# Linear attention of a fused network: low weight halves subtracted on GpSimd, turned k copied on ScalarE, a shorter layer norm on VectorE

## The chip, the cores and the metric

The kernel runs on one core of a Trainium2 chip, as one program. The metric is the time on the device in microseconds (us). A core has five engines, each with its own in-order queue: TensorE (PE in the profile; its weight loads are PEld), VectorE (DVE), ScalarE (ACT), GpSimd (POOL) and SyncE (SP), which here issues transfers. They work side by side and wait for each other through semaphores.

## The reference, cut to what matters

The whole network has four pairs of a token mixer and a mixture of experts, on x of shape (16, 64, 16, 16). The change lies in the first mixer, a linear attention with 8 heads of 16 channels, 256 tokens per image and 16 memory columns:

```python
def _L0_conv_ref(x, memory, W_qkv, W_out, b_out, ln_g, ln_b):
    b, c, h, w = x.shape
    n = h * w
    x_ext = concatenate([x.reshape(b, c, n), broadcast(memory)], axis=2)
    q, k, v = split(einsum('oc,bcn->bon', W_qkv, x_ext), 3, axis=1)
    q = softmax(to_heads(q), axis=2) * SCALE
    k = softmax(to_heads(k), axis=3)
    v = to_heads(v)
    context = einsum('bhdn,bhen->bhde', k, v)
    out = einsum('bhde,bhdn->bhen', context, q)[..., :n].reshape(b, HEADS * DIM_HEAD, n)
    y = einsum('oc,bcn->bon', W_out, out) + b_out[None, :, None]
    mean, var = jnp.mean(y, axis=1), jnp.var(y, axis=1)
    return (y - mean) / sqrt(var + EPS) * ln_g[None, :, None] + ln_b[None, :, None]

x = x + _L0_conv_ref(_ln_c(x), ...)
```

The mixture of experts that follows has weights w1 and w3 of 8 experts with 682 hidden channels. The kernel multiplies in pairs of 16-bit halves, so it needs each weight as a high half (the weight times 64, rounded to 16 bits) and a low half (what the rounding left). These halves are made during the linear attention.

## The kernel before

The 16 images are 4096 tokens, in 32 tiles of 128. The linear attention (function `linear_attention`, lines 495 to 790) works through 8 groups of 4 tiles (two images). Every engine has its program written out in the order in which it runs, a group 0, a loop over the others, and a tail; nothing else sets the order.

In a group, TensorE turns the exponentials of k (L637, L639), turns q (L644), multiplies the keys of the next group (L620), the context (L655, L657), half of the next q and v (L628), the mix of context and W_out (L663), the other half of q and v, and y (L671).

VectorE takes the maxima of k (L741, L742) and q (L747), shifts q (L748), centres y of the previous group (`centre`, L709 to L713), normalises q (L754 to L756), copies turned k from PSUM (L760), inverts the sums of k (L763 to L765), and then, while TensorE multiplies, makes the variance of the previous group's y (`variance`, L717, L718), one low half (`split_low(g, 0)`, L733), and the end of its layer norm (`finish`, L724 to L728). Then it masks the context (L773), makes the other low half, and scales the mix (L780).

ScalarE exponentiates k and q (L581, L583, L587), copies v (L590) and the next group's x (L592), makes a high half (`split_high(g, 0)`, L574), copies the turned memory part of k (L595), squares y (L570), copies turned q (L600) and makes the second high half. GpSimd does one operation per group: the power -0.5 of the variance (L687).

SyncE loads the expert weights in 16 chunks of 704 columns into two places of the staging buffer `w_stage` (L553); it waits for the low half of the chunk (semaphore `w_split`) before it overwrites its place. Ahead of the first group the stage's own weights are loaded, ScalarE makes the high half of W_qkv (L562), VectorE the low half (L694), and TensorE's first keys matmul (L620) waits for that.

On VectorE the helper `c.link` puts a semaphore and a wait behind an operation whose result the next one reads.

Of the kernel before, what the change touches and what calls it, by code (L numbers as in the profile page):

```python
# [24 lines left out]
P = 128  # L25
C = 64
# [66 lines left out]
def metaformer(nc, x, ident, wt_rank, selector_d, sort_d, rows_d, slots_d, L0, F0, L1, F1, L2, F2, L3, F3, out):  # L93
    ctx = ExitStack()
    with ctx:
# [399 lines left out]
        def linear_attention():  # L495
# [25 lines left out]
            y_st = sbl("y_st", [P, 4, TPG])  # L521

            mem_ps = sem("l0_mem_ps")
            l0_setup, qvk_low = sem("l0_setup"), sem("l0_qvk_low")
            QVK_HIGH, MEM_KV = 1, 2
            w_high_e = sem("l0_experts_w_high")
            x_copied, k_ps, qv_ps = sem("l0_x_copied"), sem("l0_k_ps"), sem("l0_qv_ps")
# [12 lines left out]
            with nc.Block() as block:  # L540
# [18 lines left out]
                def _(act):  # L559
# [11 lines left out]

                    def split_high(g, n):
                        act.wait_ge(w_loaded[n], g * 32 + 32)
                        nc.scalar.activation(w16[:, 0, bass.ds(g * (2 * CHUNK0) + n * CHUNK0, CHUNK0)],  # L574
                                             w_stage[:, n * CHUNK0:(n + 1) * CHUNK0], ACT.Copy,
                                             scale=WEIGHT_SCALE).then_inc(w_high_e, 1)

                    def group(g, first=False, last_group=False):
                        act.wait_ge(k_max, g + 1)
                        for b in range(2):  # L580
                            nc.scalar.activation(k_exp[:, b, 0:N], kp[:, b, :], ACT.Exp, scale=UNSCALE,  # L581
                                                 bias=nk_max[:, b, 1:2], accum_out=k_sum[:, b, 0:1])
                            last = nc.scalar.activation(k_exp[:, b, N:], k_mem[:, :], ACT.Exp,  # L583
                                                        bias=nk_max[:, b, 1:2], accum_out=k_sum[:, b, 1:2])
                        last.then_inc(k_exped, 1)
                        act.wait_ge(q_shifted, g + 1)
                        nc.scalar.activation(q_tok[:, :, :, :], q_tok[:, :, :, :], ACT.Exp,  # L587
                                             scale=UNSCALE).then_inc(q_exped, 1)
                        act.wait_ge(qv_ps, g + 1)
                        nc.scalar.activation(v_tok[:, :, :], v_ps, ACT.Copy, scale=UNSCALE).then_inc(v_copied, 1)  # L590
                        if not last_group:
                            nc.scalar.copy(x_grp[:, :], x16[:, bass.ds((g + 1) * GTOK, GTOK)]).then_inc(x_copied, 1)  # L592
                        split_high(g, 0)
                        act.wait_ge(kt_ps, g + 1)
                        nc.scalar.copy(kt_mem[:, :, :], ps[0:MEM, 4, 0:2 * HID0].rearrange(  # L595
                            "p (b d) -> p b d", b=2)).then_inc(ktm_copied, 1)
                        if not first:
                            square(g - 1)
                        act.wait_ge(qt_ps, g + 1)
                        nc.scalar.copy(q_ch[:, :], ps[:, 7, :]).then_inc(qt_copied, 1)  # L600
                        split_high(g, 1)
# [80 lines left out]

                @block.gpsimd
                def _(pool):
                    with pool.Fori(0, GROUPS) as g:
                        pool.wait_ge(y_var, g + 1)
                        nc.gpsimd.tensor_tensor(y_st[:, 3, :], y_st[:, 2, :],  # L687
                                                neg_half[:, :].broadcast_to((P, TPG)), ALU.pow).then_inc(y_rstd, 1)

                @block.vector  # L690
                def _(dve):
# [3 lines left out]
                                                   ALU.mult, ALU.subtract).then_inc(qvk_low, 1)  # L695
                    dve.wait_ge(l0_setup, MEM_KV)
                    c.link(nc.vector.tensor_reduce(nk_mem[:, :], k_mem[:, :], AX.X, ALU.max, negate=True))
                    y, y2 = y_tok[:, 0, :, :], y_tok[:, 1, :, :]

                    def wide4(v, n=C):  # L700
# [5 lines left out]
                    def centre(g):  # L706
# [2 lines left out]
                        c.link(nc.vector.tensor_tensor(y, ps[:, 6, 256:512].rearrange("p (t c) -> p t c", t=TPG),  # L709
                                                       rows(0), ALU.add))  # L710
                        c.link(nc.vector.tensor_reduce(y_st[:, 0, :], y, AX.X, ALU.add, negate=True))
                        c.link(nc.vector.tensor_scalar(y_st[:, 0, :], y_st[:, 0, :], 1.0 / C, None, ALU.mult))
                        nc.vector.tensor_tensor(y, y, wide4(y_st[:, 0, :]), ALU.add).then_inc(y_sq_in, 1)  # L713

                    def variance(g):
                        dve.wait_ge(y_sq, g + 1)
# [4 lines left out]
                    def finish(g):  # L721

                        dve.wait_ge(y_rstd, g + 1)
                        c.link(nc.vector.tensor_tensor(y, y, wide4(y_st[:, 3, :]), ALU.mult))  # L724
                        c.link(nc.vector.tensor_tensor(y, y, rows(1), ALU.mult))
                        c.link(nc.vector.tensor_tensor(y, y, rows(2), ALU.add))
                        xg = x_tok[:, bass.ds(g * TPG, TPG), :]
                        c.link(nc.vector.tensor_tensor(xg, xg, y, ALU.add))  # L728

                    def split_low(g, n):  # L730
                        dve.wait_ge(w_high_e, 2 * g + (n + 1))
                        col = g * (2 * CHUNK0) + n * CHUNK0
                        nc.vector.scalar_tensor_tensor(w16[:, 1, bass.ds(col, CHUNK0)],  # L733
                                                       w_stage[:, n * CHUNK0:(n + 1) * CHUNK0], WEIGHT_SCALE,
                                                       w16[:, 0, bass.ds(col, CHUNK0)], ALU.mult,
                                                       ALU.subtract).then_inc(w_split, 1)

                    def group(g, first=False):
                        dve.wait_ge(k_ps, g + 1)
# [11 lines left out]
                        if not first:  # L751
# [4 lines left out]
                        nc.vector.tensor_tensor(q_tok[:, :, :, :], q_tok[:, :, :, :],  # L756
                                                q_st[:, 1, :, :].unsqueeze(3).broadcast_to((P, TPG, HEADS0, DH0)),
                                                ALU.mult).then_inc(q_ready, 1)
                        dve.wait_ge(kt_ps, g + 1)
                        nc.vector.tensor_copy(kt[:, :, :], ps[:, 3, :].rearrange(  # L760
                            "p (t d) -> p t d", t=TPG)).then_inc(kt_copied, 1)

                        c.link(nc.vector.tensor_tensor(k_inv[:, :], k_sum[:, :, 0], k_sum[:, :, 1], ALU.add))  # L763
                        c.link(nc.vector.reciprocal(k_inv[:, :], k_inv[:, :]))
                        c.link(nc.vector.tensor_scalar(k_inv[:, :], k_inv[:, :], DH0 ** -0.5, None, ALU.mult))  # L765
                        if not first:
                            variance(g - 1)
                        split_low(g, 0)
                        if not first:
                            finish(g - 1)  # L770
                        dve.wait_ge(ctx_ps, g + 1)
# [2 lines left out]
                                                ps[:, 5, 0:2 * P].rearrange("p (b d) -> p b d", b=2),  # L774
                                                head_mask[:, :].unsqueeze(1).broadcast_to((P, 2, HID0)),
                                                ALU.mult).then_inc(ctx_ready, 1)
                        split_low(g, 1)
                        dve.wait_ge(mix_ps, g + 1)
                        for b in range(2):
                            last = nc.vector.tensor_scalar(mix[:, b, :], ps[:, 6, b * C:(b + 1) * C],  # L780
                                                           k_inv[:, b:b + 1], None, ALU.mult)
                        last.then_inc(mix_ready, 1)

                    group(0, first=True)
                    with dve.Fori(1, GROUPS) as g:
                        c.loop(g, 15, start=1)
                        group(g)
                    c.end(GROUPS - 1)
                    for part in (centre, variance, finish):
# [1987 lines left out]
```

## Time and profile before

| | |
|---|---|
| runs | 1174.88 us median of 3 (1171.37 to 1176.23) |
| profiled execution | 1168.96 us, its span 1167.0 us |
| busy in the span | PE 899.4, PEld 588.7, DVE 748.2, ACT 632.9, POOL 261.4 us |
| mean granted TensorE clock | 0.835 of 2.4 GHz |
| the linear attention | from about 27 to 148 us of the span |

The rows below come from the profiled execution. Times in a timeline count from the start of the span. Behind an instruction stands, in brackets, how long its engine was idle before it and what released it.

### The profile page before, as it was taken

The numbers are of one execution on the slowest core, as the hardware profiler recorded it, in microseconds if no ns is written. First come the engines' busy times: TensorE is split into PE (matmuls) and PEld (weight loads), VectorE is DVE, ScalarE is ACT, GpSimd is POOL, SyncE is SP. The second block draws the span as 40 slices with busy tenths as digits, with TensorE's granted clock in tenths as the row PEclk, the third lists the DMA queues.
The fourth block names the chain that finished last, engine by engine and source line by source line (L and its number), as shares of the span: only waits on it lengthen the run. The fifth ranks groups of instructions, "written<-read, shape, count | busy, mean of one in ns | idle before, by whom it ended". The sixth has DMA issues, their size and how long they took to land. (4 is left out here: it accounts for less than half of the span.)

```text
span 1167.0 us, 21857 instructions
## 1 busy us (share of the span) xinstructions
PE 899.4 (77%) x6760; PEld 588.7 (50%) x6760; DVE 748.2 (64%) x1971; ACT 632.9 (54%) x1286; POOL 261.4 (22%) x272
## 2 busy tenths in 40 slices
PE   4688714599999953668888875997776999968297
PEld 2576511399999943546666652343442333325142
DVE  6588779644444426878888867777685444445754
ACT  4434320144444434578888854875755777746163
POOL 2000020377777743000000001012130000015100
PEclk9556555599999976559999996999796999989599
DMA  3222042011111120001011100000200000000000
GB/s 112 61 60 63 26 67 57 12 26 26 24 25 24 25 83 13 37 10 56 36 54 52 38 17 12 1 0 1 56 1 2 1 0 0 0 11 11 1 0 37
DMA packets 25266, 33.07 MB, mean 28 GB/s; under 512 B 11376, under 2 KB 14422, under 8 KB 24814
## 3 DMA queue, kind: packets, MB, share of 16 engines
q1 hardware_dynamic: 20206, 27.50, 8.1%
q0 software_dynamic: 4992, 4.67, 2.1%
q8 instruction: 41, 0.67, 0.2%
q14 instruction: 27, 0.22, 0.1%
HBM read 19.31 MB, written 4.91 MB: 21 GB/s over the span
## 5 line engine op out<-in xcount | busy, mean ns | idle before, releaser
L1044 ACT ACTIVATE hid_stage<-ps,b_col_sb 128x512 f32<-128x512 f32 x192 | 122.8, 684 | 47.0 <-PE ps L985 46.8
L1673 DVE SCALAR_TENSOR_TENSOR routed_hid_stage<-ps,routed_act_stage 128x512 f32<-128x512 f32 (+1 forms) x117 | 70.5, 603 | 112.3 <-ACT routed_act_stage L1457 112.3
L1457 ACT ACTIVATE routed_act_stage<-ps 128x512 f32<-128x512 f32 x117 | 69.9, 597 | 96.1 <-PE ps L1746 96.0
L1756 PE MATMUL ps<-w_sb,routed_hid_stage 128*128 x936 | 117.5, 269 | 0.0
L1746 PE MATMUL ps<-routed_x_stage,w_sb 128*128 128x256 f16 x858 | 114.6, 275 | 0.6 <-ACT routed_x_stage L1465 0.6
L1756 PEld LDWEIGHTS ps<-w_sb,routed_hid_stage 128*128 128x128 f32 x936 | 113.6, 192 | 1.4
L985 PE MATMUL ps<-x_sb,w_sb 128*128 (+1 forms) x384 | 103.6, 388 | 6.1 <-ACT hid_stage L1044 6.1
L1002 PE MATMUL ps<-hid_stage,w_sb 128*64 128x512 f32 x384 | 105.3, 627 | 0.0
L1077 DVE TENSOR_TENSOR gated_stage<-ps,rt_sb 128x512 f32<-128x512 f32 x64 | 44.2, 691 | 86.4 <-PE ps L1017 86.0
L1510 POOL DMA_INDIRECT routed_got_stage<-expert_rows,take_stage x78 | 80.3, 1030 | 81.3 <-DVE give_stage L1650 57.8
L401 POOL TENSOR_TENSOR st_sb<-st_sb,neg_half_sb 128x4 f32 (+1 forms) x32 | 37.5, 1172 | 264.9 <-DVE st_sb L396 264.9
L1746 PEld LDWEIGHTS ps<-routed_x_stage,w_sb 128*128 x858 | 84.2, 104 | 9.1 <-issue 0.9
L1518 POOL DMA_INDIRECT expert_out<-routed_rows_stage,give_stage x78 | 78.2, 1003 | 25.5 <-issue 22.3
L311 POOL TENSOR_TENSOR st_sb<-st_sb,neg_half_sb 128x16 f32<-128x16 f32 x6 | 17.3, 2901 | 279.3 <-DVE st_sb L245 279.3
L985 PEld LDWEIGHTS ps<-x_sb,w_sb 128*128 128x128 f16 x384 | 34.8, 98 | 57.2 <-ACT hid_stage L1044 33.5
L1084 DVE TENSOR_TENSOR x_tok_sb<-x_tok_sb,gated_stage 128x256 f32 (+1 forms) x128 | 54.4, 425 | 6.9 <-DVE gated_stage L1077 0.8
L2188 DVE CUSTOM_DVE_ANT_0 sq_sb<-ps,rel_bias_sb 128x256 f32<-128x256 f32 x128 | 47.6, 420 | 16.2 <-PE ps L2086 13.1
L2169 ACT COPY w_stage_sb<-ps 128x512 f32<-128x512 f32 x64 | 37.4, 585 | 33.9 <-PE ps L2108 33.9
L2164 ACT ACTIVATE sq_sb<-sq_sb,nmax_stage 128x256 f32<-128x256 f32 x128 | 54.5, 500 | 0.3 <-DVE nmax_stage L2188 0.3
L2164 ACT ACTIVATE xn_tok_sb<-xn_tok_sb,nmax_stage 128x256 f32<-128x256 f32 x128 | 54.6, 501 | 0.0
L337 PE MATMUL ps<-idn_sb,xn_tok_sb 128*64 128x128 f32 x96 | 18.3, 380 | 45.9 <-DVE xn_tok_sb L253 45.9
L1017 PEld LDWEIGHTS ps<-idn_sb,y_sb_stage 128*128 128x128 f32 x256 | 26.8, 140 | 52.6 <-issue 49.5
(382 smaller groups left out, 1898.1 us busy)
## 6 DMA issues: line engine op xcount, KB each, us to landing
w_stage_sb<-f_w SPq DMA_DIRECT2D x32, 176.0 KB, 3.1
x_sb<-w_sb SPq DMA_DIRECT2D x16, 256.0 KB, 2.4
rt_sb<-vals_stage SPq DMA_DIRECT2D x16, 256.0 KB, 2.3
rel_bias_sb<-bias_bands SPq DMA_DIRECT2D x16, 128.0 KB
w_stage_sb<-f_w SPq DMA_DIRECT2D x14, 128.0 KB, 3.0
w_sb<-f_w SPq DMA_DIRECT2D x1, 1536.0 KB
routed_got_stage<-expert_rows,take_stage POOLq DMA_INDIRECT x78, 2.6
expert_out<-routed_rows_stage,give_stage POOLq DMA_INDIRECT x78, 2.2
```

The source lines that it names most:

```text
L985: last = nc.tensor.matmul(ps[:, n % H_BANKS, :], w16[:, part, col:col + P], xg, start=(part == 0), stop=(part == 1))
L1002: last = nc.tensor.matmul(ps[half * C:(half + 1) * C, Y + p % 2, :], w2[:, at_w2:at_w2 + C], hid[:, (n - 1 + half) % RING, :], start=(m == 0),
L1044: nc.scalar.activation(hid[:, n % RING, :], ps[:, n % H_BANKS, :], func, bias=b1_col[:, b:b + 1], scale=UNSCALE).then_inc(h_act, 1)
L1084: nc.vector.tensor_tensor(xg, xg, gated[:, :, half, :], ALU.add).then_inc(added, 1)
L1457: nc.scalar.activation(act_h[:, n, :], ps[:, H1 + (q + n) % 2, :], ACT.Silu, scale=UNSCALE).then_inc(h_act, 1)
L1510: nc.gpsimd.indirect_dma_start(out=got[:, b % GOT, h, :], out_offset=None, in_=rows_d[:, :], in_offset=bass.IndirectOffsetOnAxis(ap=take[: ...
L1518: nc.gpsimd.indirect_dma_start(out=slots_d[:, :], out_offset=bass.IndirectOffsetOnAxis(ap=give[:, 2 * b + h:2 * b + h + 1], axis=0), in_=y ...
L1673: last = nc.vector.scalar_tensor_tensor(hid[:, q % 2, n, 0:full], ps[:, H3 + (q + n) % 2, 0:full], UNSCALE, act_h[:, n, 0:full], ALU.mult, ...
L1746: last = nc.tensor.matmul(o, w16[:, part, bass.ds(col, P)], xb[:, q % 2, :], start=(part == 0), stop=(part == 1))
L1756: last = nc.tensor.matmul(ps[:, Y + q % 2, h * C:(h + 1) * C], hid[:, q % 2, n, a * BLK + h * P:a * BLK + (h + 1) * P], w2[:, bass.ds(e * ...
L2164: last = nc.scalar.activation(prob[k % RING][:, a, :], prob[k % RING][:, a, :], ACT.Exp, bias=nmax[:, k % RING, a:a + 1], scale=-1.0)
L2188: last = nc.vector.tensor_tensor_reduce(out=prob[k % RING][:, a, :], in0=ps[:, k % SB, a * N:(a + 1) * N], in1=rel_bias[:, nt, hp + 4 * a, ...
```

## The change

- The low half of each expert chunk is no longer made by VectorE but by GpSimd, as a plain subtraction. For that ScalarE first scales the staged chunk in place and then, in a second operation that waits for the first, rounds it into the high half. GpSimd's loop is now: low half 0 of group g, power of group g-1, low half 1 of group g.
- Turned k is copied from PSUM by ScalarE, ahead of the memory part, and the first high half moves behind the two copies.
- The layer norm: the mean's division is folded into the centring, the scaling by the inverse deviation and by ln_g becomes one operation per tile, and ln_b is added once to all of x_tok by GpSimd ahead of the stage; VectorE waits for that (`x_biased`) before its first group.
- The factor DH0 ** -0.5 is folded into the scaling of the mix.

```diff
 def split_high(g, n):
     act.wait_ge(w_loaded[n], g * 32 + 32)
-    nc.scalar.activation(w16[:, 0, bass.ds(g * (2 * CHUNK0) + n * CHUNK0, CHUNK0)],
-                         w_stage[:, n * CHUNK0:(n + 1) * CHUNK0], ACT.Copy,
-                         scale=WEIGHT_SCALE).then_inc(w_high_e, 1)
+    chunk = w_stage[:, n * CHUNK0:(n + 1) * CHUNK0]
+    nc.scalar.activation(chunk, chunk, ACT.Copy, scale=WEIGHT_SCALE).then_inc(w_high_e, 1)
+    act.wait_ge(w_high_e, g * 4 + (2 * n + 1))
+    nc.scalar.copy(w16[:, 0, bass.ds(g * (2 * CHUNK0) + n * CHUNK0, CHUNK0)],
+                   chunk).then_inc(w_high_e, 1)
...
     # ScalarE, in group(g)
-    split_high(g, 0)
     act.wait_ge(kt_ps, g + 1)
+    nc.scalar.copy(kt[:, :, :], ps[:, 3, :].rearrange("p (t d) -> p t d", t=TPG)).then_inc(kt_copied, 1)
     nc.scalar.copy(kt_mem[:, :, :], ...).then_inc(ktm_copied, 1)
+    split_high(g, 0)
...
 # GpSimd
-with pool.Fori(0, GROUPS) as g:
+def power(g):
     pool.wait_ge(y_var, g + 1)
     nc.gpsimd.tensor_tensor(y_st[:, 3, :], y_st[:, 2, :],
                             neg_half[:, :].broadcast_to((P, TPG)), ALU.pow).then_inc(y_rstd, 1)
+
+def split_low(g, n):
+    pool.wait_ge(w_high_e, g * 4 + (2 * n + 2))
+    col = g * (2 * CHUNK0) + n * CHUNK0
+    nc.gpsimd.tensor_tensor(w16[:, 1, bass.ds(col, CHUNK0)],
+                            w_stage[:, n * CHUNK0:(n + 1) * CHUNK0],
+                            w16[:, 0, bass.ds(col, CHUNK0)], ALU.subtract).then_inc(w_split, 1)
+
+pool.wait_ge(loaded["l0"], want["l0"])
+nc.gpsimd.tensor_tensor(x_tok[:, :, :], x_tok[:, :, :],
+                        ln_rows[:, 2, :].unsqueeze(1).broadcast_to((P, NT, C)),
+                        ALU.add).then_inc(x_biased, 1)
+split_low(0, 0)
+split_low(0, 1)
+with pool.Fori(1, GROUPS) as g:
+    split_low(g, 0)
+    power(g - 1)
+    split_low(g, 1)
+power(GROUPS - 1)
...
 # VectorE, ahead of group 0
+dve.wait_ge(x_biased, 1)
...
 # VectorE, centre(g)
-c.link(nc.vector.tensor_scalar(y_st[:, 0, :], y_st[:, 0, :], 1.0 / C, None, ALU.mult))
-nc.vector.tensor_tensor(y, y, wide4(y_st[:, 0, :]), ALU.add).then_inc(y_sq_in, 1)
+nc.vector.scalar_tensor_tensor(y, wide4(y_st[:, 0, :]), 1.0 / C, y, ALU.mult,
+                               ALU.add).then_inc(y_sq_in, 1)
...
 # VectorE, finish(g)
-c.link(nc.vector.tensor_tensor(y, y, wide4(y_st[:, 3, :]), ALU.mult))
-c.link(nc.vector.tensor_tensor(y, y, rows(1), ALU.mult))
-c.link(nc.vector.tensor_tensor(y, y, rows(2), ALU.add))
+for t in range(TPG):
+    last = nc.vector.scalar_tensor_tensor(y[:, t, :], y[:, t, :], y_st[:, 3, t:t + 1],
+                                          ln_rows[:, 1, :], ALU.mult, ALU.mult)
+c.link(last)
 xg = x_tok[:, bass.ds(g * TPG, TPG), :]
 c.link(nc.vector.tensor_tensor(xg, xg, y, ALU.add))
-
-def split_low(g, n):
-    dve.wait_ge(w_high_e, 2 * g + (n + 1))
-    col = g * (2 * CHUNK0) + n * CHUNK0
-    nc.vector.scalar_tensor_tensor(w16[:, 1, bass.ds(col, CHUNK0)],
-                                   w_stage[:, n * CHUNK0:(n + 1) * CHUNK0], WEIGHT_SCALE,
-                                   w16[:, 0, bass.ds(col, CHUNK0)], ALU.mult,
-                                   ALU.subtract).then_inc(w_split, 1)
...
 # VectorE, group(g)
-dve.wait_ge(kt_ps, g + 1)
-nc.vector.tensor_copy(kt[:, :, :], ps[:, 3, :].rearrange(
-    "p (t d) -> p t d", t=TPG)).then_inc(kt_copied, 1)
+dve.wait_ge(k_exped, g + 1)
 c.link(nc.vector.tensor_tensor(k_inv[:, :], k_sum[:, :, 0], k_sum[:, :, 1], ALU.add))
 c.link(nc.vector.reciprocal(k_inv[:, :], k_inv[:, :]))
-c.link(nc.vector.tensor_scalar(k_inv[:, :], k_inv[:, :], DH0 ** -0.5, None, ALU.mult))
 if not first:
     variance(g - 1)
-split_low(g, 0)
 if not first:
     finish(g - 1)
...
-split_low(g, 1)
 dve.wait_ge(mix_ps, g + 1)
 for b in range(2):
     last = nc.vector.tensor_scalar(mix[:, b, :], ps[:, 6, b * C:(b + 1) * C],
-                                   k_inv[:, b:b + 1], None, ALU.mult)
+                                   k_inv[:, b:b + 1], DH0 ** -0.5, ALU.mult, ALU.mult)
```

## Rows read from the trace of the kernel before

**Rows 1.** Windows of one group each: length, busy per engine, granted clock, DMA share, GB/s

```profile
77.40:90.40 13.00, 11.16 (x53) 9.07 (x53) 10.88 (x27) 5.63 (x16) 1.01 (x1) 0.50 0.18 54
90.40:103.00 12.60, 10.23 (x60) 8.04 (x60) 11.72 (x29) 5.81 (x17) 1.01 (x1) 0.69 0.21 60
```

**Rows 2.** Waits from 34 to 148 us: who waited for whom, us, times, longest

```profile
PE ps L644 <- DVE q_tok_stage L756: 11.3, 8, 1.9
...
DVE ctx_t_stage L773 <- PE ps L657: 7.4, 6, 3.5
```

**Rows 3.** Timeline of one group from 76.88: start, duration, engine, line, operation

```profile
76.88 0.69 DVE L741 TENSOR_REDUCE nk_max_stage<-ps 128x2 f32<-128x512 f32 x1
...
77.80 0.47 ACT L581 ACTIVATE k_exp_stage<-ps,nk_max_stage 128x256 f32<-128x256 f32 x1 [6.25 <-DVE nk_max_stage L742]
...
80.29 0.61 ACT L592 COPY x_grp_stage<-x_sb 128x512 f16 x1
...
80.58 0.42 PE L639 MATMUL ps<-idn_sb,k_exp_stage 128*16 128x128 f32 x1
...
81.56 0.69 DVE L756 TENSOR_TENSOR q_tok_stage<-q_tok_stage,q_st_stage 128x512 f32<-128x512 f32 x1
...
87.83 0.42 DVE L773 TENSOR_TENSOR ctx_t_stage<-ps,head_mask_stage 128x256 f32<-128x256 f32 x1 [0.79 <-PE ps L657]
...
90.05 0.69 DVE L741 TENSOR_REDUCE nk_max_stage<-ps 128x2 f32<-128x512 f32 x1
```

**Rows 4.** Groups by form, 34 to 148 us: busy us, mean ns, idle before

```profile
L733 DVE SCALAR_TENSOR_TENSOR w_sb<-w_stage_sb,w_sb 128x704 f32 x14 | 12.7, 905 | 0.6
...
L574 ACT ACTIVATE w_sb<-w_stage_sb 128x704 f32 x12 | 9.5, 794 | 0.0
...
L687 POOL TENSOR_TENSOR y_st_stage<-y_st_stage,neg_half_sb 128x4 f32<-128x4 f32 x8 | 8.1, 1007 | 116.8 <-DVE y_st_stage L718 116.8
...
L724 DVE TENSOR_TENSOR y_tok_stage<-y_tok_stage,y_st_stage 128x256 f32<-128x256 f32 x8 | 3.4, 425 | 1.8 <-POOL y_st_stage L687 1.1
...
L570 ACT ACTIVATE y_tok_stage<-y_tok_stage 128x256 f32<-128x256 f32 x8 | 3.3, 411 | 8.1 <-DVE y_tok_stage L713 8.1
...
L595 ACT COPY kt_mem_stage<-ps 16x256 f32<-16x256 f32 x8 | 2.8, 346 | 0.0
...
L712 DVE TENSOR_SCALAR y_st_stage<-y_st_stage 128x4 f32<-128x4 f32 x8 | 1.4, 170 | 0.3
...
L742 DVE SCALAR_TENSOR_TENSOR nk_max_stage<-nk_max_stage,nk_mem_stage 128x2 f32<-128x2 f32 x8 | 1.3, 161 | 0.3
```

**Rows 5.** Two lines of GpSimd copies in later stages: ns min/median/max

```profile
L414 POOL COPY xn_tok_sb<-xn_group_sb x16: 394/397/625, 749.5 to 1044.5; 128x256 f32 x16
...
L2253 POOL COPY x_two_stage<-xn_ch_sb x8: 604/609/685, 816.7 to 855.7; 64x512 f32<-64x512 f32 x8
```

**Rows 6.** Timeline of the convolution: one VectorE line beside a GpSimd copy, and alone

```profile
1064.90 0.38 POOL L2490 COPY conv_img_stage<-xn_ch_sb 64x240 f32<-64x240 f32 x1
1064.98 0.57 DVE L457 SCALAR_TENSOR_TENSOR xn_tok_sb<-st_sb,x_tok_sb 128x256 f32<-128x256 f32 x1
...
1069.46 0.43 DVE L457 SCALAR_TENSOR_TENSOR xn_tok_sb<-st_sb,x_tok_sb 128x256 f32<-128x256 f32 x1
```

**Rows 7.** Timeline ahead of the first group

```profile
34.31 0.52 ACT L562 ACTIVATE qvk_stage<-qvk_w_stage 128x384 f16<-128x384 f32 x1 [7.51 <-DMA ln_rows_stage<-l_rows]
...
36.02 1.03 PE L620 MATMUL ps<-x_grp_stage,qvk_stage 128*128 128x512 f16 x2 [0.55 <-ACT v_mem_stage L566]
```

**Rows 8.** DMA issues of the staging buffer: count, size of each, median us to landing

```profile
w_stage_sb<-f_w SPq DMA_DIRECT2D x32, 176.0 KB, 3.1
```

**Rows 9.** Timeline of the group from 90.05, and of the last group

```profile
100.26 0.42 DVE L773 TENSOR_TENSOR ctx_t_stage<-ps,head_mask_stage 128x256 f32<-128x256 f32 x1
...
101.90 0.69 DVE L741 TENSOR_REDUCE nk_max_stage<-ps 128x2 f32<-128x512 f32 x1
...
138.42 0.42 DVE L773 TENSOR_TENSOR ctx_t_stage<-ps,head_mask_stage 128x256 f32<-128x256 f32 x1
```

More of the change, by code:

```diff
@@ L523, in linear_attention @@
             mem_ps = sem("l0_mem_ps")
-            l0_setup, qvk_low = sem("l0_setup"), sem("l0_qvk_low")
+            l0_setup, qvk_low, x_biased = sem("l0_setup"), sem("l0_qvk_low"), sem("l0_x_biased")
             QVK_HIGH, MEM_KV = 1, 2
@@ L785, in _ @@
                     with dve.Fori(1, GROUPS) as g:
-                        c.loop(g, 15, start=1)
+                        c.loop(g, 11, start=1)
                         group(g)
```

## The prediction

> **What bounds the kernel now.** The change touches one stage, linear attention, so I read the windows over it first, then its waits, then one group instruction by instruction. In the windows [rows 1] a group takes about 13 us: TensorE is busy for 11.2 of them at a granted clock of 0.50 (1.2 GHz), VectorE for 10.9, ScalarE for 5.6 and GpSimd for 1.0. Busy shares alone would call VectorE nearly as tight as TensorE. The waits say how the two alternate [rows 2]: TensorE waits for VectorE at the turn of q (L644 for L756, 8 times), and VectorE waits for TensorE at the context (L773 for L657, 6 times, 7.4 us).
>
> One group in order of time [rows 3], all times from its first VectorE operation at 76.88: q is scaled until 5.37 (L756); TensorE then turns q, multiplies the next keys and the context without a stop; the context arrives and is masked at 10.95 (L773); the mix and its scaling bring the next group at 13.17. So the period is 5.37 of VectorE, 5.58 of TensorE, and 2.22 from L773 to the next L741. What VectorE does between 5.37 and 10.95 (copy of turned k, k_inv, variance, one low half, layer norm) fits into TensorE's 5.58, with about 0.8 us to spare; the second low half fits under the mix. Most of what this change takes off VectorE thus lies beside TensorE's work.
>
> **What the change removes.** Per group VectorE loses two subtractions of 0.91 us (L733), the copy of turned k, the mean's division of 0.17 (L712) with some 0.04 of gap, one small k_inv operation, and in the layer norm three operations of 0.43 (like L724) for four of 128x64 [rows 4]. A 128x64 scalar_tensor_tensor isn't in the trace; between 128x2 (L742, 0.16) and 128x256 (0.43) it is worked out at 0.16 + 62 x 0.00104 = 0.22. Four in a row are 0.9 without overlap and, if each starts a little before the last ends, 0.6; I take 0.8. The layer norm's end is then 0.8 + 0.1 + 0.43 = 1.33 instead of about 1.9. Of all this only the division lies ahead of q's scaling, on the path: 0.2 per group. In the tail after the last group nothing covers the layer norm: 0.2 + 0.6 = 0.8 us gained.
>
> **What it adds on ScalarE.** The copy of turned k (about 0.6, like L592's 0.61), and each high half becomes two operations of 0.79 (L574) with a wait in between. ScalarE takes its queue in order. In [rows 3] the x copy ends at 80.90, that is 4.02, and the last transpose of k at 81.00, 4.12. So: k copy 4.15 to 4.73, kt_mem (L595, 0.35, overlapping by 0.1) to 4.98, scaling to 5.7, rounding to 6.55. Behind them stand the square (L570, 0.41) to 6.9 and the copy of q, needed only by the y matmuls at 13. TensorE finds turned k at 4.73 and wants it after 7. ScalarE itself has room.
>
> **What it adds on GpSimd.** Two subtractions of 704 elements, with two operands, per group, and one addition of 2048 per partition ahead of the stage. The trace has no streaming two-operand operation on GpSimd. Its copies [rows 5] give 0.397 us for 256 elements and 0.609 for 512: 0.185 + 0.83 ns per element. If the second operand were free, X = 0.77 us; if two reads and the write took turns, 0.185 + 3 x 0.83 x 0.704 = 1.94; with two reads in turn 1.35. A copy already reads and writes within its 0.83 ns, so I take 1.35. The addition by the same three counts: 1.9, 3.6, 5.3, and I take 3.6. The Trainium skill, GPSIMD Engine Reference, section Performance versus the Vector engine, speaks against this move: its two-operand add takes 4.5 us for 2048 elements, about twice VectorE. By it X would be an estimated 1.55, the addition 4.5, and the sum below 12.8 instead of 9.0; no run here shows it yet.
>
> **The new wait.** GpSimd's loop is subtraction 0, power of the previous group, subtraction 1. The power, which gates the layer norm's end, now queues behind subtraction 0, which waits for the second ScalarE operation at 6.55. VectorE's queue is in order too: behind the layer norm's end stands L773, and behind that the mix and the next group. From 6.6: subtraction 0 to 7.95 (square and variance, about 0.6 more after 6.9, are ready by 7.6), power (L687, 1.01) from 8.0 to 9.01, layer norm from 9.06 to 10.4. That is still before the context, at about 10.75 now. Without more, nothing is lost.
>
> But subtraction 1 starts when the power ends, the same moment as the layer norm's end. What such a pair does is in the trace [rows 6]: GpSimd's copy runs from 1064.90 to 1065.28, and a VectorE operation of 256 elements with both inputs in SBUF that starts at 1064.98 takes 0.57, where it takes 0.43 with GpSimd idle (1069.46); it ends 0.27 after the copy. It stood until the copy was over. The Trainium skill, SBUF — State Buffer, section Who interferes with whom, says the same as a rule: a VectorE instruction with two SBUF inputs and a GpSimd instruction that reads SBUF take one shared read port in turn, each for its whole length. This trace agrees for the copies. All five operations of the layer norm's end have two SBUF inputs. So they and subtraction 1 add up in either order: 9.06 + 1.33 + 1.35 + 0.05 = 11.8 until L773, and 14.0 until the next group. In general the period is 11.3 + 2X while that exceeds 12.97 (13.17 less 0.2).
>
> **The prologue** has the same pair. The addition starts with the first ScalarE operation at 34.3 [rows 7] and lasts to 37.9; VectorE's L694, two SBUF inputs, wants to start at about 34.9 and the first keys matmul (36.02) needs it. With 0.5 us more after the addition the keys start at 38.4: 2.4 us late. The later wait for the addition is then already met. With X's other ends it is 0.7 and 4.1.
>
> **SP's queue** reloads the staging buffer after each subtraction: 3.1 us to landing [rows 8]. Subtraction 1 ends by 11.8, the buffer is full by 15 and wanted at 21 (7.4 into the next group, behind the copy of q). Hidden by 6 us.
>
> **The sum.** Five groups with a full period at 1.2 GHz: 14.0 - 13.17 = 0.84 each, 4.2. The group that began at 90.05 had a raised clock (0.69 in its window) and reached its L773 at 100.26 and the next group at 101.90: 10.2 and 11.85 [rows 1, 9]; now 11.8 + 1.64 = 13.4, so 1.6 more. The last group reached L773 at 138.42, 10.2 after its start at about 128.2 (two periods of 13.17 after 101.90) [rows 9]; now 11.8, 1.6 more. Group 0 has no layer norm to end: 0. Prologue 2.4, tail -0.8. Together 4.2 + 3.2 + 2.4 - 0.8 = +9.0 us. The profiled execution took 1168.96 us (span 1167.0), so it would take 1178; it lies 5.9 below the median of the runs, 1174.88, on which the forecast stands: **1184 us**, 0.8% slower. X = 1.94 gives +19, 1194; X = 0.77 about 0 (5 x -0.2, twice +0.4, prologue 0.7, tail -0.8), 1174.5. The 128x4 tensor_scalar of the variance may also have to stand until subtraction 0 is over: 0 to 0.2 a group, no row shows it, I take 0. 0.5% (5.9 us) is about what a measurement of this kernel can tell from no change; the sum passes it from X = 1.16.
>
> **Rivals.**
> *GpSimd slower than two reads in turn.* X from 1.45 to 1.94: 1186 to 1194. For it: its power takes 1 us for four elements, so its loops are not cheap. Chance 0.24.
> *No loss.* Either X is under 1.16, or the two engines do not stand for each other with such operations. Then the period is TensorE's, 12.97: 5 x -0.2, the raised-clock and the last group +0.2 each (10.4 against 10.2), prologue about +0.5 because the first maximum waits for the addition, tail -0.8: -1, 1174. For it: VectorE's subtraction L733 beside the power took 0.91 on average [rows 4], but the power reads four elements only. Against it: [rows 6]. Chance 0.29.
> *Faster.* One mechanism: TensorE's clock rises. With VectorE's queue emptied, TensorE's 5.58 could shrink as in the group of [rows 9], where the clock was up and VectorE then was the limit. If also nothing stands, L773 comes at 10.4 and the next group 1.64 later: 12.04, a gain of 1.13 in five groups, in all -5.5 us: 1169. It decides only if the clock is up in all five; before, it was up in one of eight. Chance 0.07.
>
> **How the numbers follow.** Forecast (X 1.16 to 1.45 and turns taken) 0.40, from 1181 to 1187. With the slower GpSimd 0.24, slower by over 0.5% has 0.64, the same 0.29, faster 0.07. The range 1173 to 1192 leaves out the faster case and the top of the slowest.
>
> **What would show it.** Right: the subtraction on GpSimd at 1.2 to 1.6 us; the power starting at once behind subtraction 0; the layer norm's five operations about 1.4 us longer together than alone, or subtraction 1 longer; L773 waiting for nothing of TensorE's; periods near 14; L694 ending at 38. Wrong: L773 still waiting for L657, periods of 13 or less, subtractions under 1 us, or a granted clock above 0.50 in most groups.

## The result, and the profile after

The changed kernel takes **1186.6 us** (median of 10 runs, 1181.33 to 1190.26); the kernel before, beside it on the same chip, 1173.97. The ratio is 1.0117, 95% interval 1.009 to 1.0145: slower by over 0.5%. The profiled execution took 1183.23 us, its span 1181.2.

Two windows of one group each, after (columns as in [rows 1]):

```profile
82.36:96.66 14.30, 11.59 (x55) 9.24 (x53) 9.93 (x22) 7.67 (x19) 4.02 (x3) 0.50 0.17 50
96.66:110.95 14.29, 10.40 (x55) 8.35 (x53) 9.92 (x23) 7.67 (x19) 4.02 (x3) 0.62 0.18 50
```

VectorE's busy time fell from 10.88 to 9.93 us [rows 1], and yet a group takes 14.30 in place of 13.17. It takes as long where the granted clock is 0.62 on average: TensorE no longer sets it. The waits of the layer say the same (who waited for whom, us, times, longest):

```profile
PE ps L666 <- DVE ctx_t_stage L784: 11.9, 7, 2.8
PE ps L647 <- DVE q_tok_stage L772: 9.3, 8, 1.5
DVE ctx_t_stage L784 <- PE ps L660: 5.3, 1, 5.3
```

Before, VectorE waited six times for TensorE's context [rows 2]. Now it waits once, in group 0, which has no layer norm to end, and TensorE waits seven times for the masked context. One group after, in order of time, against [rows 3] (a merged row "x4" spans four instructions):

```profile
82.36 0.69 DVE L757 TENSOR_REDUCE nk_max_stage<-ps 128x2 f32<-128x512 f32 x1
...
86.83 0.69 DVE L772 TENSOR_TENSOR q_tok_stage<-q_tok_stage,q_st_stage 128x512 f32<-128x512 f32 x1
...
88.16 0.78 ACT L577 CAST w_sb<-w_stage_sb 128x704 f32 x1
88.84 0.41 ACT L570 ACTIVATE y_tok_stage<-y_tok_stage 128x256 f32<-128x256 f32 x1
89.14 1.52 POOL L696 TENSOR_TENSOR w_sb<-w_stage_sb,w_sb 128x704 f32 x1 [10.19 <-ACT w_sb L577]
89.35 0.42 DVE L740 TENSOR_REDUCE y_st_stage<-y_tok_stage 128x4 f32<-128x256 f32 x1 [1.56 <-ACT y_tok_stage L570]
...
89.81 0.88 DVE L741 TENSOR_SCALAR y_st_stage<-y_st_stage 128x4 f32<-128x4 f32 x1
...
90.77 1.01 POOL L690 TENSOR_TENSOR y_st_stage<-y_st_stage,neg_half_sb 128x4 f32<-128x4 f32 x1
91.74 1.52 POOL L696 TENSOR_TENSOR w_sb<-w_stage_sb,w_sb 128x704 f32 x1
91.81 2.12 DVE L748 SCALAR_TENSOR_TENSOR y_tok_stage<-y_tok_stage,y_st_stage,ln_rows_stage 128x64 f32<-128x64 f32 x4 [1.12 <-POOL y_st_stage L690]
94.10 0.42 DVE L752 TENSOR_TENSOR x_tok_sb<-x_tok_sb,y_tok_stage 128x256 f32 x1 [0.17 <-DVE y_tok_stage L748]
94.56 0.42 DVE L784 TENSOR_TENSOR ctx_t_stage<-ps,head_mask_stage 128x256 f32<-128x256 f32 x1
...
96.66 0.69 DVE L757 TENSOR_REDUCE nk_max_stage<-ps 128x2 f32<-128x512 f32 x1
```

q's scaling (L772) is no longer on the path. From the transposes of k the chain runs through ScalarE (two copies of turned k, then the two conversions, the second at 88.16), GpSimd (subtraction 0, then the power, then subtraction 1) and VectorE (the end of the layer norm beside subtraction 1). The four operations take 2.12 us, and end 0.67 after subtraction 1. The variance's 128x4 tensor_scalar (L741) starts at 89.81 and ends at 90.69, 0.03 after subtraction 0. The tensor_reduce L740 before it, with one input, ran beside the same subtraction in its usual 0.42.

The prologue, against [rows 7]:

```profile
34.74 4.40 DVE L716 SCALAR_TENSOR_TENSOR qvk_stage<-qvk_w_stage,qvk_stage 128x384 f16<-128x384 f32 x1 [7.63 <-ACT qvk_stage L562]
...
39.24 1.01 PE L623 MATMUL ps<-x_grp_stage,qvk_stage 128*128 128x512 f16 x2 [3.90 <-DVE qvk_stage L716]
```

Groups by form after, against [rows 4, 5] (busy us, mean ns, idle before):

```profile
L696 POOL TENSOR_TENSOR w_sb<-w_stage_sb,w_sb 128x704 f32 x14 | 21.3, 1520 | 70.6 <-ACT w_sb L577 70.6
...
L701 POOL TENSOR_TENSOR x_tok_sb<-x_tok_sb,ln_rows_stage 128x2048 f32<-128x2048 f32 x1 | 4.5, 4496 | 12.8 <-DMA ln_rows_stage<-l_rows 12.8
```

The staging loads land in 3.1 us as in [rows 8]. The last group reaches its masked context at 151.64, 12.1 after its start, where it was 10.2 [rows 9], and the layer ends at 160.71 in place of 148.15.

**Where 12.6 us went.** By the marks of the two traces: prologue 3.23 (the first maximum at 40.40 against 37.17); the five groups at 1.2 GHz 1.12 to 1.16 each, 5.68; the group that had the raised clock 2.44 (14.29 against 11.85); the last group 1.90; the tail -0.66; group 0 -0.03. That is 12.56, and the medians differ by 12.6. From the end of this layer to the end of the span the profiled executions of all kernels below take 1018.7 to 1027.2, whatever the layer did, so their loops are compared by rows of the layer and the kernels by their medians.

### The profile page after: what moved, and what is told of

It reads as the page before. It is cut to its first block and busy times, and to the rows that moved or that the text cites. A ratio compares the mean times of both kernels' runs of the same rounds, so it can differ in the third digit from the quotient of the medians.

```text
span 1181.2 us, 21840 instructions
## 1 busy us (share of the span) xinstructions
PE 905.0 (77%) x6760; PEld 592.1 (50%) x6760; DVE 741.1 (63%) x1939; ACT 650.1 (55%) x1310; POOL 290.7 (25%) x289
## 5 line engine op out<-in xcount | busy, mean ns | idle before, releaser
L401 POOL TENSOR_TENSOR st_sb<-st_sb,neg_half_sb 128x4 f32 (+1 forms) x32 | 37.5, 1173 | 266.8 <-DVE st_sb L396 266.8
L2198 DVE CUSTOM_DVE_ANT_0 sq_sb<-ps,rel_bias_sb 128x256 f32<-128x256 f32 x128 | 47.6, 420 | 15.2 <-PE ps L2096 12.7
```

What stands on the lines that cost most here:

```text
L2198: last = nc.vector.tensor_tensor_reduce(out=prob[k % RING][:, a, :], in0=ps[:, k % SB, a * N:(a + 1) * N], in1=rel_bias[:, nt, hp + 4 * a, ...
```

## The experiments

"Period" is the time from one group's first maximum to the next. For each kernel it is given where it repeats.

**1. Subtraction 1 later.** Edit of the changed kernel, in GpSimd's loop:

```diff
                         power(g - 1)
+                        pool.wait_ge(ctx_ready, g + 1)
                         split_low(g, 1)
```

> The changed kernel, but GpSimd's second subtraction of a group waits until the context is masked (one more wait on ctx_ready), so that it runs while VectorE has no operation with two SBUF inputs. Theory (the two engines take turns at the SBUF reads): the layer norm's four operations take 0.6 to 0.8 us instead of 2.1, L784 comes at 10.8 us of the group instead of 12.2 and stands on TensorE again, the period falls from 14.3 to 13.0; in all 9 to 10 us less than the changed kernel, some 3 us over the kernel before (ratio 1.002 to 1.004), which is the prologue. Rival (the power comes late because it queues behind subtraction 0, and that alone costs): the period stays at 14.3, the ratio at 1.011.

Measured: 1175.88 us, ratio 1.0032 (1.0008 to 1.0056), period 13.06. Rows of one group:

```profile
98.98 1.52 POOL L696 TENSOR_TENSOR w_sb<-w_stage_sb,w_sb 128x704 f32 x1 [6.66 <-ACT w_sb L577]
...
99.65 0.88 DVE L742 TENSOR_SCALAR y_st_stage<-y_st_stage 128x4 f32<-128x4 f32 x1
...
101.65 0.87 DVE L749 SCALAR_TENSOR_TENSOR y_tok_stage<-y_tok_stage,y_st_stage,ln_rows_stage 128x64 f32<-128x64 f32 x4 [1.12 <-POOL y_st_stage L690]
```

Alone the four take 0.87, not 2.12. One moved subtraction gives back 1.23 of the 14.29. Subtraction 0 still holds up the variance. So one step of the expectation did not quite come: TensorE's context is done at 102.84, and L785 masks it only at 103.15, behind the layer norm.

**2. The power first, then both subtractions.**

```diff
-                        split_low(g, 0)
                         power(g - 1)
+                        split_low(g, 0)
                         split_low(g, 1)
```

> The changed kernel with GpSimd's loop as power, subtraction 0, subtraction 1. Theory of turns: the power starts 0.8 us earlier, but now both subtractions stand beside the layer norm's end; the four operations wait for subtraction 0 (1.5) and, if subtraction 1 gets in ahead of the addition to x_tok, that waits another 1.5: period 13.7 with one, 14.9 with both. Rival (the queue behind subtraction 0 costs): the layer norm ends 0.8 us earlier, the period falls to 13.5 or to TensorE's 13.0, with the four operations at 0.6 to 0.8 us.

Measured in one run: 1193.26 us (the kernel before beside it 1174.16), period 14.88.

```profile
90.62 0.17 DVE L741 TENSOR_SCALAR y_st_stage<-y_st_stage 128x4 f32<-128x4 f32 x1
90.86 1.01 POOL L690 TENSOR_TENSOR y_st_stage<-y_st_stage,neg_half_sb 128x4 f32<-128x4 f32 x1 [10.91 <-DVE y_st_stage L741]
91.84 2.99 POOL L696 TENSOR_TENSOR w_sb<-w_stage_sb,w_sb 128x704 f32 x2
91.91 3.40 DVE L748 SCALAR_TENSOR_TENSOR y_tok_stage<-y_tok_stage,y_st_stage,ln_rows_stage 128x64 f32<-128x64 f32 x4 [1.12 <-POOL y_st_stage L690]
95.48 0.42 DVE L752 TENSOR_TENSOR x_tok_sb<-x_tok_sb,y_tok_stage 128x256 f32 x1 [0.17 <-DVE y_tok_stage L748]
```

The power starts right behind the variance and the group is longer: the four end 0.48 after the second subtraction. So the queueing of the power isn't the loss. VectorE found no way in between two subtractions that follow each other.

**3 and 4. What in subtraction 1 does it?** The edit of experiment 1, and in the old place of subtraction 1 an operation of about its length that touches a buffer nobody else uses: a memset that only writes, or a copy with one input.

```diff
                         power(g - 1)
+                        nc.gpsimd.memset(idle[:, 0, :], 0.0).then_inc(filled, 1)
+                        pool.wait_ge(ctx_ready, g + 1)
+                        pool.wait_ge(filled, g)
                         split_low(g, 1)
...
+                        nc.gpsimd.tensor_copy(idle[:, 0, :], idle[:, 1, :]).then_inc(filled, 1)
```

> As the run with the second subtraction late, and in its old place, right behind the power, GpSimd writes zeros over 1760 columns of a tile that nobody uses (about 1.5 us, as long as the subtraction, but without reading SBUF). If the reads are what the engines take in turn: the layer norm's four operations 0.6 to 0.8 us, the period 13.0, as without the filler. If any GpSimd operation beside them makes them stand: 2.1 us and a period of 14.3.

> The same with a copy of 1760 columns between two unused tiles (one input; 0.185 + 0.83 ns x 1760 = 1.65 us) in place of the zeros. If reading SBUF is enough, with one input as with two: the four operations and the copy one after the other, 2.2 us, and a period of 14.4. If only the two-operand subtraction disturbs: 0.6 to 0.8 us and 13.0.

Measured in one run each: with the memset 1177.52 us and a period of 13.06, with the copy 1182.1 and 14.42 (the kernel before 1174.16). The memset's kernel:

```profile
100.95 1.56 POOL L711 MEMSET idle_stage<- 128x1760 f32 x1
101.03 0.87 DVE L753 SCALAR_TENSOR_TENSOR y_tok_stage<-y_tok_stage,y_st_stage,ln_rows_stage 128x64 f32<-128x64 f32 x4 [1.12 <-POOL y_st_stage L692]
```

The copy's kernel:

```profile
91.94 1.65 POOL L713 COPY idle_stage<-idle_stage 128x1760 f32<-128x1760 f32 x1
92.03 2.23 DVE L755 SCALAR_TENSOR_TENSOR y_tok_stage<-y_tok_stage,y_st_stage,ln_rows_stage 128x64 f32<-128x64 f32 x4 [1.12 <-POOL y_st_stage L692]
```

GpSimd may be busy beside the four operations as long as it doesn't read SBUF; one input is enough to hold them. The Trainium skill, SBUF — State Buffer, section Who interferes with whom, says that such VectorE instructions contend with GpSimd's reads and not with one that only writes. These two runs agree: 0.87 and 2.23.

**5. The addition later.**

```diff
-                    pool.wait_ge(loaded["l0"], want["l0"])
+                    pool.wait_ge(q_ready, 1)
                     nc.gpsimd.tensor_tensor(x_tok[:, :, :], x_tok[:, :, :],
...
-                    dve.wait_ge(x_biased, 1)
...
                     def finish(g):
+                        dve.wait_ge(x_biased, 1)
```

> The changed kernel with one thing moved: GpSimd starts its addition of the bias only when the first group's queries are ready, and VectorE waits for it only ahead of the first layer norm's end. Theory (the prologue's loss is VectorE's low half of the projection weights, which reads SBUF beside GpSimd's addition and stands until it ends): that low half takes about 1.2 us again, the first keys matmul is at 36.0 instead of 39.24, the first maximum at about 37.2 instead of 40.40, and the rest is the changed kernel's, with periods of 14.3: 3.2 us less than the changed kernel, about 1183.4 against its 1186.6, a ratio to the kernel before of 1.008 to 1.009. Rival (the prologue waits for ScalarE or a load that only came later in the changed kernel): the first keys stay at 39.2 and the ratio at 1.0117. Second rival: the addition, now beside group 0, holds up that group's VectorE operations that read two SBUF operands, and the first period becomes about 2 to 4 us longer, so that nothing is won.

Measured: 1185.01 us, ratio 1.0089 (1.006 to 1.0117); the ratio of the changed kernel was 1.0117, so about 3.3 us less. Periods 14.3; the first is 13.26, as in the changed kernel (13.23), so the second rival fell.

```profile
34.34 0.56 DVE L716 SCALAR_TENSOR_TENSOR qvk_stage<-qvk_w_stage,qvk_stage 128x384 f16<-128x384 f32 x1 [7.24 <-ACT qvk_stage L562]
```

0.56, as in the kernel before, against 4.40: the prologue's loss was this operation standing beside the addition. (The expected 1.2 was too long.) Behind VectorE's last use of q the 4.5 us cost nothing.

**6. Addition late, both subtractions late.** Experiment 5, and the order power, wait for the masked context, both subtractions.

```diff
-                        split_low(g, 0)
                         power(g - 1)
+                        pool.wait_ge(ctx_ready, g + 1)
+                        split_low(g, 0)
                         split_low(g, 1)
```

> Addition late as in the run before; and in the loop GpSimd does the power first, then waits until the masked context is written, and only then does both subtractions, one after the other, when VectorE has no layer norm to do. Theory (all of the loss is the turn-taking of GpSimd's subtractions and addition with VectorE's layer norm and low half): the variance's tensor_scalar takes about 0.17 us again, the four operations about 0.87 together, the period falls to 12.9 to 13.1, the prologue costs nothing, the tail stays 0.7 shorter: 1171 to 1175, a ratio of 0.998 to 1.000. Rival (GpSimd's splits themselves are too late for the memory or for ScalarE's next chunk): periods over 13.5 with ScalarE's convert waiting for GpSimd, ratio over 1.004.

Measured: 1178.61 us, ratio 1.0045 (1.002 to 1.007), period 13.58. The rival's numbers came, but not its mechanism, nor the theory's: ScalarE waits for no subtraction, the four take 0.87, and still 0.6 is missing. The trace has a third victim:

```profile
87.16 2.99 POOL L696 TENSOR_TENSOR w_sb<-w_stage_sb,w_sb 128x704 f32 x2 [2.76 <-DVE ctx_t_stage L785]
...
89.39 0.78 DVE L759 SCALAR_TENSOR_TENSOR nk_max_stage<-nk_max_stage,nk_mem_stage 128x2 f32<-128x2 f32 x1
```

L759 scales two numbers per partition, normally in 0.16, and ScalarE's exponentials wait for it. Here it ends 0.02 after the second subtraction.

**7. The second subtraction behind the next maximum.** Experiment 6 with

```diff
                         split_low(g, 0)
+                        pool.wait_ge(k_max, g + 2)
                         split_low(g, 1)
```

(the last group, which has no next, is written out without it).

> The run with addition and both subtractions late, with GpSimd's second subtraction moved once more: it waits until the next group's key maximum is scaled. In the run before it the 128x2 scalar_tensor_tensor that scales that maximum took 0.78 us in place of 0.16, and ended as GpSimd's second subtraction ended. Theory (that one small operation stands behind the subtraction, and as ScalarE's exponentials wait for it, its 0.62 us is what keeps the period at 13.58): it takes 0.16 again and the period falls to about 12.96; the layer ends some 4 us earlier than 149.4. Rival (the period of 13.58 comes from TensorE's order and the raised clock that is missing): the small operation takes 0.16 and the period stays above 13.3.

Measured in one run: 1173.89 us (the kernel before beside it 1170.44); the small operation takes 0.16 (160 to 163 ns, eight times), the period from the third group on is 12.96 to 12.97 (11.98 and 11.96 in two groups with a granted clock of 0.64 and 0.65), the layer ends at 145.27 against 149.39. The theory held for the layer; with nothing standing the period is the 12.97 that the prediction worked out for TensorE. The layer ends 2.9 earlier than in the kernel before, and the single time, with what varies behind the layer, does not show it.

**8. The change without GpSimd's subtractions.** The changed kernel with the kernel before's `split_high` and, on VectorE, its `split_low` in their old places.

```diff
+                        split_low(g, 0)
                         if not first:
                             finish(g - 1)
...
+                        split_low(g, 1)
                         dve.wait_ge(mix_ps, g + 1)
```

> The changed kernel with one part of the change undone: the low halves are subtracted by VectorE again, with ScalarE's conversion in one operation; the copy of k on ScalarE, the shorter layer norm and the addition on GpSimd stay. Theory (the other parts are sound and the loss in the loop is GpSimd's subtractions alone): the period falls from 14.29 to 12.9 to 13.1, the prologue stays 3.2 longer than in the kernel before, the four operations take 0.87 together: 1173 to 1176 beside 1171 to 1174 for the kernel before, a ratio of 1.000 to 1.004. Rival (the copy of k on ScalarE or the reordered conversions cost as well): period over 13.3, ratio over 1.005.

Measured: 1171.25 us, ratio 1.0008 (0.9983 to 1.0033), period 12.95 to 13.07 from the second group on, but 11.5 and 11.3 in two with a granted clock of 0.63 and 0.65 (a third, at 0.65, took 12.96). The copy of k on ScalarE and the short layer norm cost nothing; the prologue's addition stayed in, and the shorter periods pay for it.

**9 and 10. Is VectorE's relief worth anything?** TensorE idles 1.1 us a group ahead of q's transposes. The first run is experiment 6 with the next group's keys put there, and the square ahead of the first conversion on ScalarE; the second is the kernel before with the keys moved, nothing else.

```diff
+                        if not last_group:
+                            keys(g + 1)
                         pe.wait_ge(q_ready, g + 1)
...
                         last.then_inc(qt_ps, 1)
-                        if not last_group:
-                            keys(g + 1)
```

> As the run before, and on TensorE the next group's keys stand ahead of the wait for the queries, and on ScalarE the square stands ahead of the first chunk's conversion. Theory (with the turn-taking gone, TensorE's order with its wait for the queries sets the period, about 13.0 of it with some 1.1 idle ahead of the transposes of the queries): the keys fill that idle time, the period falls to about 12.1, and the kernel takes 1165 to 1168, a ratio of 0.992 to 0.995. Rival (VectorE's chain of 12.4 or more sets the period as well): the period stays at 12.4 to 13.0 and the ratio at 0.997 to 1.000.

> The kernel before with that one move of TensorE's keys and nothing else. If VectorE's busy time (11.9 to 12.4 a group with the splits and the eight operations of the layer norm's end) is what bounds it: period about 12.5 to 13.2, ratio 0.996 to 1.000, so that the run before wins by what the change took off VectorE. Rival (TensorE's order alone bounded it): the same 12.1 period as the run before and a ratio of 0.992 to 0.995, and the change's relief of VectorE is worth nothing.

Measured: 1166.2 us, ratio 0.9956 (0.9929 to 0.9983), and 1170.36, 0.9972 (0.9945 to 1.0). In the first the mean period was 12.13 as expected, but by another road, so that the match is luck: the granted clock was 0.59 to 0.70 in all seven, the last five alternate between 13.3 and 11.06, and L759 takes 0.79 in the middle and 1.36 at most. Its ratio misses the expected 0.992 to 0.995. In the second the period is 12.3, between the two expectations. The intervals overlap: the relief can't be told from these two.

**11. Keys early, nothing in line.** Experiments 7 and 9 together.

> The run with keys early, and GpSimd's second subtraction behind the next group's scaled key maximum. There the small scaling took 0.79 us in the middle and 1.36 at most in place of 0.16, on the path to ScalarE's exponentials. Theory: it takes 0.16, each of seven periods gives back 0.6 to 1.2 us, so that their mean falls from 12.13 to 11.0 to 11.5, and the kernel takes 1158 to 1163, a ratio of 0.988 to 0.993. Rival (VectorE's other operations, or the gate on TensorE's clock, take up what is won): mean period 11.8 to 12.1 and a ratio of 0.994 to 0.996.

Measured: **1159.68 us**, ratio 0.9911 (0.9879 to 0.9943): it beats both kernels. Two of its windows:

```profile
73.62:84.13 10.51, 9.77 (x56) 7.20 (x53) 7.98 (x24) 7.67 (x19) 3.46 (x4) 0.65 0.24 69
...
96.23:108.34 12.11, 11.49 (x55) 8.96 (x53) 7.98 (x23) 7.67 (x19) 4.04 (x4) 0.50 0.21 60
```

At 1.2 GHz a group takes 12.1 with TensorE busy for 11.49 of it, and VectorE waits 1.1 for its context: TensorE is the bound. L764, the small scaling, takes 0.16 throughout. The mean period is 11.70, above the expected 11.0 to 11.5: the long periods fell from 13.3 to 12.1 and the short ones from 11.06 to 10.5, but two of seven were short in place of three. The granted clock was up in three of the seven here, against all seven in experiment 9.

**12. The same with the low halves on VectorE** (experiment 8, addition late, keys early). The expectation calls the square early too, but this kernel leaves it behind ScalarE's first conversion, which is one operation here.

> Keys early, the addition late, the square early, and the low halves on VectorE: everything of the change but GpSimd's subtractions. If the relief of VectorE by 2 us a group is worth something once nothing stands in line, this is slower than the run with GpSimd's subtractions placed behind the maximum: mean period 12.0 to 12.6 against 11.0 to 11.5, ratio 0.993 to 0.998. Rival (GpSimd's subtractions are worth nothing even when well placed, as VectorE has that much idle time ahead of the context and the mix): the mean period is the same as in that run within 0.2.

Measured: 1162.41 us, ratio 0.9928 (0.9904 to 0.9951), mean period 11.76. The rival's mean came, within 0.06 of the run before, and the intervals of the two ratios overlap. But the equal means have different parts:

```profile
83.88:95.98 12.10, 11.47 (x55) 8.95 (x53) 9.69 (x25) 6.21 (x17) 1.01 (x1) 0.50 0.22 60
...
107.12:118.18 11.06, 9.20 (x56) 6.75 (x53) 9.65 (x26) 6.21 (x17) 1.01 (x1) 0.73 0.22 65
```

At 1.2 GHz both kernels take 12.1: there the 2 us a group that the low halves take on VectorE are worth nothing. The short groups, all with the granted clock up, take 11.06 to 11.59 here (four) and 10.44 and 10.51 in the run before (two), and TensorE waits up to 1.2 for VectorE's masked context here. So the means agree with the clock up in five of seven groups here and in three there, which may be luck. Whether the low halves or the later square make the short groups longer, these runs don't separate. Another pair of its rows:

```profile
102.77 1.01 POOL L688 TENSOR_TENSOR y_st_stage<-y_st_stage,neg_half_sb 128x4 f32<-128x4 f32 x1 [11.10 <-DVE y_st_stage L727]
102.78 0.93 DVE L744 SCALAR_TENSOR_TENSOR w_sb<-w_stage_sb,w_sb 128x704 f32 x1
```

## Why the prediction came out as it did

Forecast 1184 in a range of 1173 to 1192; measured 1186.6. Direction and mechanism were right; most terms of the sum were too small, and the price of a subtraction fell into the first rival's bracket (X from 1.45, 1186 to 1194), not the forecast's. The difference was forecast at 9.0 and came as 12.6; that 1186.6 lies only 2.6 from the forecast is in part luck, as the kernel before measured 0.9 lower this time.

- **Relief off the path.** Right. What VectorE lost lay beside TensorE's 5.58 us: without GpSimd's subtractions the period is 12.96 and the kernel at 1.0008 (experiment 8), and with them placed where they disturb nothing it is 12.97 (experiment 7): the 0.2 worked out, in both.
- **X, one subtraction.** Forecast 1.35 by "two reads in turn"; measured 1.52. The addition, forecast 3.6, took 4.50. Between the two sizes, taken as one line, that is (4.50 - 1.52) / 1344 = 2.2 ns per element, where the copy's slope gave 0.83: 2.7 counts of a copy, neither two nor three. The bounds of 0.77 and 1.94 held; the choice between them failed. The Trainium skill, GPSIMD Engine Reference, section Performance versus the Vector engine, gave 4.5 and an estimated 1.55, and this trace agrees with both. The sum by it, 12.8 (12.7 by the prediction's own steps), is near the 12.56 that came, in part by luck: the five groups at 1.2 GHz lost 0.5 less than by it, the group with the raised clock 0.45 more.
- **The turn-taking.** Right, and shown: removed by moving one subtraction (1), lengthened by putting two in a row (2), absent with a GpSimd operation that only writes (3). Forecast for the end of the layer norm with subtraction 1: 2.68; measured 2.71. That is luck, as its parts were off both ways: the end alone is 0.87 + 0.17 + 0.42 = 1.46, not 1.33, and subtraction 1, 1.52 long, adds 1.25, not the whole X of 1.35. Of the prediction's two signs, a longer layer norm or a longer subtraction 1, only the first came: the 14 subtractions take 1.52 on average, and the one beside the layer norm 1.52 too.
- **The wait in GpSimd's queue.** Subtraction 0 started 6.78 after the group's start (forecast 6.6), the power at 8.41 (8.0). X's 0.17 is part of that.
- **The variance's tensor_scalar.** Forecast "0 to 0.2, I take 0" for what it adds; it stands 0.7 us in each of seven groups. Since it ends with subtraction 0, behind which the power queues anyway, it costs the period little: 13.06 with it standing (1), 12.97 without (7), two kernels that differ in the order of GpSimd's loop too. The Trainium skill, SBUF — State Buffer, section Who interferes with whom, counts tensor_scalar among the operations that can contend and says that a tensor_reduce does not; L741 and L740 agree.
- **Prologue.** Forecast 2.4, measured 3.2, all of the miss from the addition's 0.9; removed in experiment 5.
- **The raised clock.** Forecast +1.6 for that group, measured +2.44. Of the 0.84 that it missed, 0.4 lie ahead of the masked context, which came 12.2 after the group's start in place of 11.8, as the power did. For the other 0.45 the step that failed is the fast 1.64 behind the masked context. After, in the group from 96.66, that stretch begins at 108.86 (L784) and takes 2.09, as in the other groups:

```profile
107.00:108.80 1.80, 0.07 (x2) 0.00 (x0) 1.64 (x5) 0.00 (x0) 0.57 (x1) 1.00 0.34 108
108.80:111.00 2.20, 1.67 (x12) 1.67 (x12) 0.95 (x5) 0.00 (x0) 0.00 (x0) 0.52 0.57 164
```

The granted clock is 0.52 there, though it is 0.62 over the whole group. The part at 2.4 GHz lay just ahead, where TensorE was busy for 0.07 of 1.80 us, waiting for VectorE, and VectorE and GpSimd set the time. The prediction's count, "up in one of eight", was also one short. Before, the next group had it in part as well:

```profile
101.90:115.06 13.16, 9.82 (x51) 7.95 (x52) 11.04 (x28) 5.63 (x16) 1.01 (x1) 0.62 0.19 55
```

It took 13.16 even so, as there the raised part lay at the group's start, from 101.90 to 105, with TensorE busy for 1.64 of the 3.10 us.
- **Last group and tail.** 1.6 and -0.8 forecast, 1.90 and -0.66 measured. SP's queue cost nothing, as forecast. ScalarE's longer queue is on the path, as the prediction has it: its second conversion releases subtraction 0.

What stays open: what VectorE's relief buys where TensorE's clock is up (11 and 12 differ there, but in the square's place as well), and what raises TensorE's clock in some groups and not in others.

## What to carry to other kernels

Before giving work to GpSimd, list what VectorE does in those same microseconds: each VectorE operation with two SBUF inputs, and a tensor_scalar too, may stand until GpSimd's reading ends, and then the move costs the critical engine most of its length (1.25 of 1.52 us here). Place GpSimd's work by order and semaphores into stretches where VectorE reads from PSUM or reduces; in the loop that turned 14.3 into 12.97 here. Relief of an engine that works in another's shadow buys nothing while the other sets the time: at 1.2 GHz, moving one group of matmuls into TensorE's idle time brought the period from 12.97 to 12.1, and 2 us a group off VectorE brought nothing.

## What the runs showed of the hardware

- A 128x2 operation that takes 0.16 us alone took up to 1.36 beside a subtraction on GpSimd (9): the size of the VectorE operation says nothing of what it can lose.
- Two GpSimd subtractions in a row, 2.99 us, kept VectorE's waiting operation out to the end of the second (2).
- Not every GpSimd operation with SBUF inputs holds VectorE for its length: VectorE's subtraction beside the 1.01 us power, which has four elements, took 0.93 (12), against 0.88 for its twin that runs with GpSimd idle in the same kernel.
